# Graph attention: outputs scaled and summed on VectorE, one exponential over 2048 columns, a buffer for normalised rows

## The diff under test

- `scale_y` on ScalarE and `add_y` on GpSimd, with the buffers `y_sb`, are gone. A new `add_y` on VectorE multiplies `ps_oy` by `rinv` and adds it to `total` in one operation per block, at the same step.
- The exponential of `row_t` runs once over 2048 columns, at the place of its former first piece; `turn` waits for both rows of a head.
- `low_part` runs one step later (`LOW_LAG`).
- `normalise` writes to `result` instead of back into `total`; it and `load_total` move ahead of `second_parts(i, 0)`, and the load waits for the normalisation instead of the store. The statistics run at steps 0, 1, 5, 7 instead of 6, 7, 8, 9.

```diff
-    LOW_LAG = TURN_LAG + 2
+    LOW_LAG = TURN_LAG + 3
...
-            def load_total(m, g, before):
-                if due(m):
+            def load_total(m, g, before, normed_before=False):
+                if normed_before:
+                    pool.wait_ge(normed, m - NORMED)
+                    pool.sem_inc(sh.pool_held, 1)
+                elif due(m):
                     pool.wait_ge(stored, 16 * m)
...
             def normalise(m, g):
                 pool.wait_ge(rstd_ready, m + 1 - NORMED)
+                pool.wait_ge(stored, 16 * m)
...
-                    last = nc.gpsimd.tensor_scalar(total[:, b, :], total[:, b, :], mean_var[:, b, 0:1],
+                    last = nc.gpsimd.tensor_scalar(result[:, b, :], total[:, b, :], mean_var[:, b, 0:1],
...
                     second_parts(i - 1, 3)
-                    if not norming:
-                        load_total(i - 1, g, before)
+                    if norming:
+                        normalise(i - 2, g - 1)
+                    load_total(i - 1, g, before, normed_before=norming)
                 if scoring:
                     second_parts(i, 0)
-                if norming:
-                    normalise(i - 2, g - 1)
-                    load_total(i - 1, g, before)
-                if not first:
-                    add_y(i - 1, 0)
...
-                if not first:
-                    add_y(i - 1, 1)
-                    if keep:
-                        store_total(i - 1, g)
+                if not first and keep:
+                    store_total(i - 1, g)
...
             def turn(r, t):
-                if j % (TILES // 2) == 0:
-                    pe.wait_ge(t_done, 2 * (ROWS * r) + (2 * (QB * h + 1) + j // (TILES // 2) + 1))
+                if j == 0:
+                    pe.wait_ge(t_done, ROWS * r + QB * (h + 1))
...
-            def exp_t(r, u, k):
-                tile = row_t[u][:, k * PIECE:(k + 1) * PIECE]
-                nc.scalar.activation(tile, tile, ACT.Exp, bias=nmax[:, u:u + 1], scale=-1.0,
-                                     accum_out=sums[:, u, k + 2:k + 3]).then_inc(t_done, 1)
+            def exp_t(r, u):
+                nc.scalar.activation(row_t[u][:], row_t[u][:], ACT.Exp, bias=nmax[:, u:u + 1], scale=-1.0,
+                                     accum_out=sums[:, u, 2:3]).then_inc(t_done, 1)
...
-                for b in range(QB):
-                    nc.scalar.activation(y_sb[h][:, b, :], ps_oy[h][:, b, :], ACT.Copy,
-                                         scale=rinv[:, QB * h + b:QB * h + b + 1]).then_inc(y_scaled[h], 1)
...
-                    if s == 8 and norming:
+                    if s == 5 and norming:
                         deviation(i - 2)
...
+            def add_y(r, h):
+                if h == 0:
+                    dve.wait_ge(total_in, 16 * r + 16)
+                else:
+                    dve.wait_ge(summed, 2 * r + 1)
+                dve.wait_ge(inv_done, 2 * r + (h + 1))
+                dve.wait_ge(y_made, 2 * r + (h + 1))
+                for b in range(QB):
+                    last = nc.vector.scalar_tensor_tensor(out=total[:, b, :], in0=ps_oy[h][:, b, :],
+                                                          scalar=rinv[:, QB * h + b:QB * h + b + 1], in1=total[:, b, :],
+                                                          op0=ALU.mult, op1=ALU.add)
+                last.then_inc(summed, 1)
...
+                    r, t = behind(i, s, OUT_LAG + 3)
+                    if r is not None and t % HEAD == 0:
+                        add_y(r, t // HEAD)
-                    for at, work in ((6, row_stats), (7, moments), (9, inverse_std)):
+                    for at, work in ((0, row_stats), (1, moments), (7, inverse_std)):
```

More of the change, by code:

```diff
@@ L556, in attention @@
         nmax = sb("nmax", [P, ROWS])
-        sums = sb("sums", [P, ROWS, 4])
+        sums = sb("sums", [P, ROWS, 3])
         rsum = sb("rsum", [P, ROWS])
@@ L560, in attention @@
         o_sb = [sb(f"o_sb{h}", [P, G]) for h in range(2)]
-        y_sb = [sb(f"y_sb{h}", [P, QB, O]) for h in range(2)]
         total = sb("total", [P, QB, O])
+        result = sb("result", [P, QB, O])
         stats = sb("stats", [P, QB, 6])
@@ L595, in attention @@
         inv_done = sem("inv_done")
-        y_scaled = [sem(f"y_scaled{h}") for h in range(2)]
         total_in = sem("total_in")
@@ L763, in load_total @@
                 pool.dma_start(total[:], before[g]).then_inc(total_in, 16)
[L765 to L771, removed]
             def store_total(m, g):
@@ L786, in normalise @@
                 pool.sem_inc(sh.pool_held, 1)
-                pool.dma_start(tiles(out)[g], total[:]).then_inc(stored, 16)
+                pool.dma_start(tiles(out)[g], result[:]).then_inc(stored, 16)
             def make_parts(i, b, parts):
@@ L902, in parts_times_v @@
                     if due(r):
-                        pe.wait_ge(y_scaled[h], QB * r)
+                        pe.wait_ge(summed, 2 * r + (h - 1))
                 if n % F_PIECE == 0:
@@ L1011, in steps @@
                         if at == 4:
-                            exp_t(r, u, 0)
-                        if at == 6:
-                            exp_t(r, u, 1)
+                            exp_t(r, u)
                     r, t = behind(i, s, HIGH_LAG)
@@ L1020, in steps @@
                         copy_o(r, t // HEAD)
-                    r, t = behind(i, s, OUT_LAG + 3)
-                    if r is not None and t % HEAD == 0:
-                        scale_y(r, t // HEAD)
-                    if s == 8 and norming:
+                    if s == 5 and norming:
                         deviation(i - 2)
@@ L1079, in add_sums @@
             def add_sums(r, h):
-                dve.wait_ge(t_done, 2 * (ROWS * r) + 2 * QB * (h + 1))
+                dve.wait_ge(t_done, ROWS * r + QB * (h + 1))
                 nc.vector.tensor_reduce(rsum[:, QB * h:QB * (h + 1)], sums[:, QB * h:QB * (h + 1), :], AX.X, ALU.add)\
@@ L1086, in invert @@
                 if due(r):
-                    dve.wait_ge(y_scaled[h], QB * r)
+                    dve.wait_ge(summed, 2 * r + (h - 1))
                 nc.vector.reciprocal(rinv[:, QB * h:QB * (h + 1)], rsum[:, QB * h:QB * (h + 1)]).then_inc(inv_done, 1)
+            def add_y(r, h):
[10 more added lines that the diff above has]
+                last.then_inc(summed, 1)
             def row_stats(r):
```

## The computation

```python
adj = maximum(adj, eye(n))
keys, queries, values = (einsum('nj,hjk->hnk', x, W) for W in (Wks, Wqs, Wvs))
atts = einsum('hqk,hmk->hqm', queries, keys) / 64 ** 0.5
atts = softmax(atts - 1e16 * (1 - adj), axis=-1)
y = einsum('hqm,hmk,hko->qo', atts, values, Wo)
out = layernorm(x + y)      # over the 256 columns, eps 1e-5, no weights
```

## The kernel as it stood

| | before |
|---|---|
| time, median of 3 | 3080.23 us (3075.33 to 3080.71) |
| profiled execution, its time / its span | 3076.28 / 3074.7 us |
| TensorE matmul (PE) busy | 2756.5 us, 90% |
| weight load (PEld) busy | 2106.0 us, 68% |
| ScalarE (ACT) busy | 2519.0 us, 82% |
| VectorE (DVE) busy | 2199.5 us, 72% |
| GpSimd (POOL) busy | 1588.3 us, 52% |

### Profiler output for the unedited kernel

The page is one execution under the profiler, slowest core; times in us unless marked ns, Lnnn a source line. Parts: engine busy times, 40 slices in busy tenths (PEclk is TensorE's granted clock), DMA queues, the critical chain, the costliest instruction groups (busy, mean ns, idle before and its releaser), DMA issues.

```text
span 3074.7 us, 76698 instructions
## 1 busy us (share of the span) xinstructions
PE 2756.5 (90%) x19430; PEld 2106.0 (68%) x19430; DVE 2199.5 (72%) x6108; ACT 2519.0 (82%) x4198; POOL 1588.3 (52%) x1074
## 2 busy tenths in 40 slices
PE   7975878787878899999999899999998989999997
PEld 4433656565666677777777677777776767766776
DVE  4434656565667678888888688888887777777775
ACT  3544767676777789999999799999998899998897
POOL 0004666665666545555555355555554455555554
PEclk8987989898989999999999899999999999999999
DMA  5898989898989998888888988888889878777775
GB/s 161 285 357 217 229 214 216 220 231 204 233 219 236 227 216 183 182 180 181 181 181 193 228 184 183 181 181 181 184 181 235 184 158 174 153 159 157 173 153 105
DMA packets 1242316, 607.26 MB, mean 198 GB/s; under 512 B 1106336, under 2 KB 1172896, under 8 KB 1236384
## 3 DMA queue, kind: packets, MB, share of 16 engines
q1 hardware_dynamic: 1226272, 535.49, 78.6%
q0 software_dynamic: 16000, 71.31, 7.0%
HBM read 237.50 MB, written 96.47 MB: 109 GB/s over the span
## 4 chain that ended last, share of the span: by engine, by line
PE 53%; SPq 10%; issue 9%; DMA 7%; POOL 6%; ACT 4%; DVE 2%; POOLq 0%; DVEq 0%; ACTq 0%
PE ps_s L855 11%; PE ps_s L860 11%; PE ps_oy L909 9%; PE ps_t L876 9%; SPq L660 8%; PE ps_oy L885 5%; PE ps_oy L894 5%; PE ps_oy L918 3%; DMA stage<-in_adj_dram 3%; POOL part L755 2%; ACT part L969 1%; DMA total<-y_scr 1%; ACT row_f L954 1%; DMA out_dram<-total 1%; POOL total L782 1%
## 5 line engine op out<-in xcount | busy, mean ns | idle before, releaser
L755 POOL TENSOR_TENSOR part<-row_f,part 128x1024 f16<-128x1024 f32 x512 | 1091.4, 2141 | 597.9 <-ACT part L969 596.6
L855 PE MATMUL ps_s<-k_sb,q_sb 128*128 128x512 f32 x2048 | 1013.0, 495 | 244.5 <-DVE ext L1056 194.6
L1056 DVE CUSTOM_DVE_ANT_0 row_f<-ps_s,mask 128x512 f32<-128x512 f32 x1024 | 697.2, 685 | 332.5 <-POOL part L755 189.3
L1076 DVE TENSOR_TENSOR low_w<-ps_t,high_w 128x512 bf16<-128x512 f32 x1024 | 705.3, 689 | 182.2 <-ACT high_w L977 171.6
L1056 DVE CUSTOM_DVE_ANT_0 row_t<-ps_s,mask 128x512 f32<-128x512 f32 x1024 | 691.6, 687 | 184.6 <-PE ps_s L860 165.4
L860 PE MATMUL ps_s<-kx_sb,qx_sb 128*128 128x256 bf16 x4096 | 817.4, 282 | 0.0
L909 PE MATMUL ps_oy<-turned,vf_sb 128*128 128x256 f16 x4096 | 789.3, 275 | 16.2 <-DMA turned<-part 16.1
L977 ACT CAST high_w<-ps_t 128x512 fp32r<-128x512 f32 x1024 | 593.1, 579 | 185.5 <-PE ps_t L876 184.7
L954 ACT ACTIVATE row_f<-row_f,nmax 128x1024 f32<-128x1024 f32 x512 | 589.4, 1151 | 181.7 <-DVE nmax L1068 181.5
L876 PE MATMUL ps_t<-ident,row_t 128*128 128x128 f32 x4096 | 625.3, 276 | 0.0
L855 PEld LDWEIGHTS ps_s<-k_sb,q_sb 128*128 128x128 f32 x2048 | 395.5, 193 | 320.6 <-DVE ext L1056 245.2
(11 more groups left out here) (78 smaller groups left out, 1604.0 us busy)
## 6 DMA issues: line engine op xcount, KB each, us to landing
mask<-mask_scr SPq DMA_DIRECT2D x192, 512.0 KB, 4.3
stage<-in_adj_dram SPq DMA_DIRECT2D x128, 512.0 KB, 5.4
mask_scr<-mask POOLq DMA_DIRECT2D x32, 1024.0 KB, 4.7
turned<-part SPq DMA_TRANSPOSE x1024, 3.3
y_scr<-total POOLq DMA_DIRECT2D x48, 256.0 KB, 4.7
total<-y_scr POOLq DMA_DIRECT2D x48, 256.0 KB, 4.1
q_scr<-high SPq DMA_DIRECT2D x32, 256.0 KB, 2.3
q_sb<-q_scr SPq DMA_DIRECT2D x128, 64.0 KB, 4.3
```

Of the source, the lines that this page charges most:

```text
L755: nc.gpsimd.tensor_tensor(part[1][u % 2][:, cols], row_f[u % 2][:, cols], part[0][u % 2][:, cols], ALU.subtract).then_inc(second_done, 1)
L855: nc.tensor.matmul(ps_s[s % S_RING][:], q_sb[h][:, b * P:(b + 1) * P], k_sb[:, c * S_W:(c + 1) * S_W], start=True, stop=False)
L1056: nc.vector.tensor_tensor_reduce(row[:, at * S_W:(at + 1) * S_W], ps_s[m % S_RING][:], mask[b][:, c * S_W:(c + 1) * S_W], 1.0, 3e38, ALU.a ...
L1076: nc.vector.tensor_tensor(low[t % RING][:], ps_t[t % T_RING][:], high[t % RING][:].bitcast(F32), ALU.subtract).then_inc(low_done, 1)
```

## Forecast, written ahead of the run

TensorE was taken to bound the middle of the kernel, with little slack behind it. The terms +60 us (33 middle rounds), -22 us (normalising) and -12 us (mask) sum to +26 us: 3106 us, between 3040 and 3160.

## Measured

Slower: a run takes 3.2% more time than it did.

The changed kernel takes 3172.97 us (median of 4, 3162.14 to 3182.77) against 3077.78 us for the kernel before (median of 4): ratio of the means 1.0318, 95% interval 1.0271 to 1.0365, slower by about 95 us. The profiled execution took 3182.77 us, its span is 3181.1 us; it is the longest of the four, 10 us above the median.

What follows compares the result with a forecast made beforehand.

Steps and rivals of the forecast that it cites:

- ScalarE loses scalings and short exponentials, about 3 us a round, and does not set the end in the clean stage: Clean stage: ScalarE loses four scalings and four of eight short exponentials, about 3 us a round, without setting the end.
- The additions and `low_part` at the row boundary stall TensorE by 0.9 us twice a round, +60 us over 33 rounds: Row boundary, two-buffer score ring with 0.2 us slack: 1.5 us between maskings stalls TensorE 0.9 us twice a round, +60 us.
- The pair of additions costs 0.8 us: VectorE gains four PSUM operations of 256 columns, estimated at 0.4 us each, 0.8 us a pair.
- The normalising rounds win 22 us: 15 normalising rounds: ScalarE's relief and private result buffer take back about 3.3 us, VectorE stalls return 1.8: -22 us.
- The mask-building rounds win 12 us: 15 mask rounds: GpSimd's addition ahead of the awaited subtraction goes, 1.28 us off, VectorE's lateness gives about half back: -12 us.
- The way to end faster: VectorE's idle 17% absorbs the additions: clean rounds 39 us, other stages give 50 to 60, about 3025 us; faster 0.30.

## Looking back

### Why the forecast failed

The forecast said 3106 us, range 3040 to 3160; measured were 3173 us. It had the direction right with the wrong mechanism. The main cause of the 95 us is a place in ScalarE's program order: the exponential over 2048 columns (2.01 us) runs whole ahead of the 0.46 us copy that feeds TensorE's product with wo, where before only a 1.15 us piece stood there. Counted from the start of the exponential, the copy starts 0.85 us later. TensorE, which had next to no idle time in a clean round (one without mask building or normalisation), now waits 1.23 us twice a round, and its clean round grows from 39.1 to 42.5 us; the rest of the 3.4 us is not taken apart. With that exponential back in two pieces the kernel took 3078.8 us, 7 us more than the kernel before; with that part alone put into the kernel before, 3197.7 us, 126 more; with the copy called ahead of the exponential and all else of the change kept, 3028.4 us, 43 less.

- **ScalarE loses scalings and short exponentials, about 3 us a round, and does not set the end in the clean stage.** This is the step that failed. By busy time it held (2519.0 to 2348.6 us), but the forecast counted the longer exponential as relief only, put its effect on TensorE at nothing, and never asked what stood behind it in the queue. Over the whole span the matmuls' waiting for the copy went from 25.5 to 145.3 us. ScalarE idled 3.21 us of a half round waiting for nmax, right after TensorE had waited 1.23 us for ScalarE. A share of 80% busy says nothing of when a certain result comes. Part of that idle time is itself made by the stall: the masking whose extreme gives this nmax had waited 2.73 us for TensorE's scores (first row of the timeline below).
- **The additions and `low_part` at the row boundary stall TensorE by 0.9 us twice a round, +60 us over 33 rounds.** The place was real, the size was not. With the copy first, where almost no wait for the copy is left, clean rounds take 39.5 us against 39.1: about 0.4 us a round and 16 us over the 33 (1349.9 against 1333.9). What is left there are waits for VectorE's masking, between 1200 and 1600 us, before:

```profile
PEld ps_s L855 <- DVE ext L1056: 3.8, 10, 0.4
```

and with the copy first:

```profile
PEld ps_s L845 <- DVE ext L1028: 13.6, 41, 0.4
```

That is four waits a round instead of one, two of them at boundaries with `low_part` but without additions; no run parts the two. The forecast added 1.5 us of work to a stretch in which it took 0.3 us for idle. Before, the stretch from the end of one masking to the start of the next was 1902.24 - 1901.24 = 1.0 us with only 0.3 us of work in it. After, in the timeline below, it is 1311.30 - 1309.86 = 1.44 us: `low_part` and the pair run in what was idle time, each started before the former one has ended, and only 0.44 us are new. At the round's other boundary with additions the stretch before was 1315.37 - 1314.79 = 0.58 us, so 0.86 us are new there. That is 1.3 us a round in sum, and TensorE's round grows by 0.4 us.

```profile
1309.17 0.69 DVE L1028 CUSTOM_DVE_ANT_0 row_t<-ps_s,mask 128x512 f32<-128x512 f32 x1 [2.73 <-PE ps_s L850]
1309.79 0.69 DVE L1048 TENSOR_TENSOR low_w<-ps_t,high_w 128x512 bf16<-128x512 f32 x1
1310.39 0.15 DVE L1035 TENSOR_REDUCE least<-ext 128x1 f32<-128x8 f32 x1
1310.46 0.86 DVE L1071 SCALAR_TENSOR_TENSOR total<-ps_oy,rinv,total 128x256 f32<-128x256 f32 x2
1311.24 0.14 DVE L1040 TENSOR_SCALAR nmax<-least 128x1 f32<-128x1 f32 x1
1311.30 0.68 DVE L1028 CUSTOM_DVE_ANT_0 row_f<-ps_s,mask 128x512 f32<-128x512 f32 x1
```

- **The pair of additions costs 0.8 us.** Right: 0.86 us.
- **The normalising rounds win 22 us.** They lost 28.9 us (649.1 to 677.9) in the profiled execution; with only VectorE's nmax moved ahead of the additions, at the same kernel time, they took 664.1, so some 14 us of this loss may differ from one execution to the next. The relief is real but the late copy ate it, and here it was later still, 2.42 us in the round below. With the copy first the 15 rounds take 614.9 us, 34 us less than before. Before, TensorE already waited here for the same copy, 22.8 us in 13 waits between 2450 and 3050 us, 1.75 us each; that row was in the trace before and pointed to the order.

```profile
2705.89 2.07 PE L907 MATMUL ps_oy<-wo_sb,o_sb 128*128 128x256 f32 x4 [2.42 <-ACT o_sb L972]
```

- **The mask-building rounds win 12 us, since the addition leaves GpSimd's queue ahead of the subtraction that VectorE waits for.** They won 23.3 us, twice that (and half of 1.28 us over 15 rounds would have been 10 us, not 12). Between 430 and 930 us VectorE waited 108.9 us for that subtraction before and 57.5 us after. With the exponential alone in one piece these rounds grew by 11.3 us (760.7 to 772.0), and with all of the change but that they shrank by 27.6 (to 733.1), so the rest of the change is worth some 28 to 35 us here; the runs do not part the additions from the order of GpSimd's other work.
- **The way to end faster: clean rounds keep 39 us, the other stages give 50 to 60 us, about 3025 us.** Nearly this happened once the copy stood first: 3028.4 us, with clean rounds of 39.5 us, 16 us lost in the middle and 29 + 34 us won in the two other stages.

So the right direction was luck: the 60 us that made the forecast "slower" were 16 us where the copy was not in the way, and without the late copy the kernel is faster than before.

What stays open: with two pieces the clean round still takes 40.2 us, with 0.36 us of waiting at each product; this 0.36 and the copy's 0.85 us of delay add up to nearly the 1.23 us of the changed kernel. In the timeline with two pieces `low_part` runs between a row's last masking and its extreme, where before it ran ahead of the masking. That delays nmax and with it ScalarE's row, and would account for the 0.36 us, but this is argued and not shown: a kernel with two pieces and `low_part` back at its former step has no measured time. Nor was the copy moved forward in the kernel before, so how much of the 43 us of gain is the copy's place and how much the rest of the change is not known for the normalising rounds; in its clean rounds, where TensorE was busy 199.5 of 200 us, there was next to nothing for it to win.

### What to carry to other kernels

Before two short operations on an in-order engine are merged into a long one, look at what stands directly behind the first piece: the merge saves busy time (here 1.15 + 1.15 - 2.01 = 0.29 us) and delays each result behind the first piece by about the second piece's length (here 0.85 us). If that result feeds the engine that bounds the kernel, call it ahead of the long operation; here this one move was worth about 139 us. An engine's idle share is no slack unless it lies where the awaited result is made, and a delay on a chain is the added work less the waiting that already stood there.

### What the runs showed of the hardware

On VectorE, masking, extreme, shift and the next masking in the kernel before left 0.7 us idle of 1.0 us between the two maskings: 0.33 us before the shift, which waits for the extreme (so in 61 of 256 cases; in the others it started at once, after 0.04 us at 1304.90), and 0.31 us before the next masking, for which the profile names no other engine. With `low_part` and the pair of additions put in, no such idle time shows: operations of 1.84 us in sum, each started 0.07 to 0.09 us before the former one ended, filled a stretch of only 1.44 us. Why the idle time goes is not shown.

TensorE's granted clock was 1.00 (2.4 GHz) in the clean window of both kernels, so the clock has no part in what the clean rounds lost. After the wait of 2.42 us in a normalising round it was 0.50 (1.2 GHz), and the products with wo took 2.07 us together instead of 1.12 us:

```profile
2705.89:2707.90 2.01, 2.01 (x5) 1.50 (x5) 0.00 (x0) 0.82 (x2) 0.00 (x0) 0.50 1.03 197
```

In that kernel's normalising window (2600 to 2800 us) the mean was 0.97; with the copy first it was 1.00.
